# Separable convolution as 128-row products of four shifts in column tiles, and a wavelet stage shared between VectorE and GpSimd

**Profile.** How to read it: one execution, slowest core, us unless ns; L and a number is a source line. 1 busy time by engine, 2 the same in 40 slices (tenths; PEclk the granted TensorE clock), 3 DMA queues, 4 the chain that set the end, 5 groups by cost and what they waited for, 6 DMA issues and landing times.

```text
span 540.6 us, 7538 instructions; the slowest of 8 cores (530.5 to 540.6 us)
## 1 busy us (share of the span) xinstructions
PE 429.8 (80%) x2545; PEld 312.8 (58%) x2545; DVE 376.0 (70%) x855; ACT 239.7 (44%) x494; POOL 162.5 (30%) x206
## 2 busy tenths in 40 slices
PE   3379899989898898899987879977528473885997
PEld 3243346459675666576775668877513162453896
DVE  4899735756486577867759888979377887873432
ACT  3445541143155356778666113142247690661331
POOL 5110111512024200532551975769411161000100
PEclk9656869788869699999997979999876867767799
DMA  5400004654856624550045358263005300600000
GB/s 131 104 5 1 0 0 129 209 171 144 270 172 207 180 68 129 148 149 3 2 127 148 123 159 285 82 212 133 0 1 160 74 0 5 173 0 2 0 2 16
DMA packets 36146, 52.97 MB, mean 98 GB/s; under 512 B 6374, under 2 KB 32060, under 8 KB 35084
## 3 DMA queue, kind: packets, MB, share of 16 engines
q1 hardware_dynamic: 34108, 48.95, 30.8%
q10 hardware_dynamic: 2000, 3.54, 2.1%
HBM read 37.42 MB, written 12.44 MB: 92 GB/s over the span
## 4 chain that ended last, share of the span: by engine, by line
PE 46%; DVE 23%; SPq 8%; POOL 7%; ACT 6%; issue 5%; DMA 4%; ACTq 0%; DVEq 0%; POOLq 0%
PE ps L1208 6%; PE ps L1283 4%; PE ps L1223 4%; PE ps L1554 3%; SPq L614 3%; PE ps L1544 3%; PE ps L1266 3%; PE ps L1049 2%; DVE arena L2510 2%; PE ps L1148 2%; PE ps L1306 2%; SPq L602 2%; SPq L626 2%; PE ps L1019 2%; PE ps L988 1%
## 5 line engine op out<-in xcount | busy, mean ns | idle before, releaser
L2007 DVE TENSOR_REDUCE nmx<-ps 128x2 f32<-128x512 f32 x96 | 63.3, 679 | 31.5 <-PE ps L988 31.1
L1578 ACT ACTIVATE arena<-ps 128x512 f32<-128x512 f32 x96 | 56.0, 588 | 51.4 <-PE ps L1006 50.8
L988 PE MATMUL ps<-k_slot,q_slot 112*128 112x256 f32 x192 | 46.8, 334 | 3.2 <-ACT arena L1714 1.9
L1006 PE MATMUL ps<-q_slot,k_slot 114*128 114x256 f32 x192 | 45.7, 324 | 3.8 <-DMA q_slot<-nmx_rows 2.9
L988 PEld LDWEIGHTS ps<-k_slot,q_slot 112*128 112x128 f32 x192 | 33.4, 213 | 12.2 <-issue 4.7
L888 POOL TENSOR_TENSOR arena<-arena 96x256 f32<-96x256 f32 x30 | 22.7, 790 | 54.1 <-ACT arena L1759 54.1
L1208 PE MATMUL ps<-arena,wqkv 96*96 96x512 f32 x64 | 37.1, 739 | 2.1 <-ACT arena L1649 2.1
L1006 PEld LDWEIGHTS ps<-q_slot,k_slot 114*128 114x128 f32 x192 | 32.4, 208 | 9.7 <-ACT arena L1578 4.8
L2371 DVE TENSOR_TENSOR arena<-arena 128x1728 f32<-128x1728 f32 x16 | 34.1, 2151 | 0.0
L1019 PE MATMUL ps<-arena 128*17 128x256 f32 x384 | 27.1, 402 | 0.0
L1759 ACT ACTIVATE arena<-arena,dw_sb 96x256 f32<-96x256 f32 x60 | 26.6, 498 | 0.3 <-POOL arena L895 0.3
(11 more groups left out here) (356 smaller groups left out, 1049.2 us busy)
## 6 DMA issues: line engine op xcount, KB each, us to landing
arena<-v_rows SPq DMA_DIRECT2D x16, 864.0 KB, 6.2
q_slot<-scr_q_top SPq DMA_DIRECT2D x12, 192.0 KB, 4.4
k_slot<-scr_k_top SPq DMA_DIRECT2D x12, 192.0 KB, 3.7
arena<-in_L_ffn_w_dram SPq DMA_DIRECT2D x1, 2304.0 KB, 13.1
q_slot<-arena SPq DMA_DIRECT2D x18, 96.0 KB, 2.7
res<-in_x_dram SPq DMA_DIRECT2D x4, 384.0 KB, 6.7
v_rows<-arena SPq DMA_DIRECT2D x8, 192.0 KB, 2.0
arena<-in_L_ffn_w_dram SPq DMA_DIRECT2D x1, 1536.0 KB, 8.2
```

Source lines behind the costliest of these rows:

```text
L988: last = nc.tensor.matmul(ps[:, SCORE_BANKS[j % 3], st * S:(st + 1) * S], q[0:-2, st * P:(st + 1) * P], k[0:-2, :], start=True, stop=True)
L1006: last = nc.tensor.matmul(ps[:, 2 + i % 2, tt * S:(tt + 1) * S], k[:, tt * P:(tt + 1) * P], q[:, :], start=True, stop=True)
L1578: nc.scalar.activation(probs[:, i % 8, :], ps[:, 2 + i % 2, :], ACT.Exp).then_inc(a.p_ready, 1)
L2007: vec.tensor_reduce(mine, ps[:, SCORE_BANKS[j % 3], :].rearrange("p (t s) -> p t s", s=S), AX, ALU.max, negate=True).then_inc(a.mx_ready, 1)
```

**Timings so far.**

| what | value |
|---|---|
| time, median of 3 runs | 540.9 us (540.38 to 542.39) |
| the profiled execution's own time and span (slowest core) | 540.6 us |
| spans of the eight cores | 530.5 to 540.6 us |
| busy: PE, DVE, ACT, POOL | 429.8, 376.0, 239.7, 162.5 us |
| share of the chain of waits: PE, DVE, SPq, POOL, ACT | 46%, 23%, 8%, 7%, 6% |
| 300 to 350 us: PE, DVE, ACT, POOL busy | 44.66, 42.27, 7.38, 36.93 us |
| 1x1 products of the wavelet stage (L1148), TensorE | 17.6 us, 32 instructions |
| their eviction on ScalarE (L1675) | 6.2 us, 8 of 774 ns |
| GpSimd adding two 96x512 fp32 operands (L846) | 1270 ns each |
| tap products on ScalarE (L1759) | 26.6 us, 60 of 498 ns |
| tap sums on GpSimd (L888, L892, L895) | 22.7, 7.2, 7.1 us |

**Computes.**

```python
# wavelet layer (x1..x4: the pixels of each 2x2 square, halved)
LL = x1 + x2 + x3 + x4;  HL = -x1 - x2 + x3 + x4
LH = -x1 + x2 - x3 + x4; HH = x1 - x2 - x3 + x4
gate = jax.nn.sigmoid(jnp.einsum('bgihw,goi->bgohw', hg, gw) + gb)   # hg: HL, LH, HH
he = (hg * gate).reshape(b, c3, h, w)
y1 = (LL - HLe - LHe + HHe) / 2   # y2, y3, y4 with other signs
out = jnp.einsum('bchw,oc->bohw', out, zc_w) + zc_b.reshape(1, -1, 1, 1)
return jnp.transpose(out, (0, 2, 3, 1)) * scale        # then x = x + this

# mixer: separable convolution over tokens, K = 9 taps, 12 groups of 16 channels
dw = jax.lax.conv_general_dilated(x, dw_w, window_strides=(1,), padding=[(PAD, PAD)], feature_group_count=d, ...)
pw = jnp.einsum('bhil,hoi->bhol', dwg, pw_w).reshape(b, d, l) + pw_b[None, :, None]
conv_attn = pw.transpose(0, 2, 1) * query
```

**Change tried.** The convolution: for every batch ScalarE's queue stores the padded query to a scratch `x_cols` in six pieces and reads it back as `shifted`, in which 128 partitions hold 32 channels at four shifts. TensorE then takes three products (taps 0 to 3, 4 to 7, and 8) for each 32 channels, in three column tiles at output partitions 0, 32 and 64. The weights for it come from 24 small products ahead of the gate products and from GpSimd. The tap products, the tap sums and the merged weights on VectorE go. The hooks' steps and the order in `SLIDING` follow: two table entries `columns` and `spread` are new, `point` takes the place of `part`.

The wavelet stage: GpSimd takes the row differences and, of the inverse, the last quarter of the rows. ScalarE adds the bias to the input ahead of the products, and VectorE scales the product out of PSUM and adds it in one instruction.

```diff
-    SPREAD, SPREAD_BATCHES = 6, 5
+    SHIFTS, QUAD = 4, 32
+    TAP_AT = (0, 4, 5)
...
-        pw_t = sb("pw_t", [CH, KC, CH])
-        merged = sb("merged", [CH, KC, KW - SPREAD, CH])
-        dw_sb = sb("dw_sb", [CH, KC, KW])
+        pw_rep = sb("pw_rep", [P, C // QUAD, QUAD])
+        conv_w = sb("conv_w", [P, len(TAP_AT), C // QUAD, QUAD])
+        dw_rep = sb("dw_rep", [P, C // QUAD, KW])
...
+        SHIFTED = SP_ - SHIFTS + 1
+        XS = C // QUAD * SP_
+        shifted = [view(at + i * XS, P, [C // QUAD, SP_]) for i in range(2)]
+        qpad = view(at + 2 * XS, CH + 1, [KC, NB, SP_])
+        catt = view(at + 2 * XS + SW, CH + 1, [KC, TOK])
...
-        TAPS_AT = 45
+        STORE_COLS, LOAD_COLS = 1, 4
         NORM_AT, TURN_AT = (42, 54, 66, 78, 90, 98, 104), (43, 55, 67, 79, 91, 101)
-        POINT_AT, GATE_AT = (64, 76, 88, 100, 109), (65, 77, 89, 101)
-        PART_AT = (107,)
-        TAP_ADDS = KC * SPREAD // 2 + 2 * KC
+        POINT_AT, GATE_AT = (52, 64, 76, 88, 100, 109), (53, 65, 77, 89, 101)
 
         LAST_STEP = NB * NH + TAIL
         KERN_AT, MAXIMA_AT, EXPONENTS_AT, WEIGHTS_AT = (85, 103), (86, 105), (87, 106), (89, 108)
         VALUES_AT = (84, 87, 92, 98)
         HALVES_AT = (92, 95, 101, 104)
-        MERGE_AT = (90,)
-        CONV_PARTS = 3
-        CONV_BANK, KERN_BANK, VALUES_BANK, FINAL_BANK = {4: 7, 5: 4, 6: 7, 7: 4}, 0, 1, 6
+        CONV_BANK, KERN_BANK, VALUES_BANK, FINAL_BANK = {5: 7, 6: 4, 7: 7}, 0, 1, 6
...
+        for n in range(SHIFTS):
+            loads.append((dw_rep[n * QUAD:(n + 1) * QUAD, :, 0:KW - n],
+                          dap("L2_attn_dw_w", n, [[KW, QUAD], [QUAD * KW, C // QUAD], [1, KW - n]])))
...
+        DVE_ROWS, POOL_ROWS = slice(0, WAVE_ROWS * 3 // 4), slice(WAVE_ROWS * 3 // 4, WAVE_ROWS)
+
+        POOL_STEPS = (("power", 0), ("differences", 0), ("power", 1), ("differences", 1), ("pixels", 0), ("pixels", 1), ("power", 2), ("power", 3))
...
+            def row_differences(half):
+
+                pool.wait_ge(wave_ready, wave_step(half, "normed"))
+                pool.wait_ge(kc1_normed, half + 1)
+                xr = wave_rows(half)
+                pool.tensor_tensor(wave_sums(hdif, half), xr[:, :, :, 1, :], xr[:, :, :, 0, :], ALU.subtract).then_inc(front_pool, 1)
+
+            def inverse(half):
+
+                pool.wait_ge(gate_ready, 6 * (half + 1))
+                pool.wait_ge(wave_ready, wave_step(half, "differences"))
+                ll, hl, lh, hh = (wave_band(bands, half, POOL_ROWS)[:, i] for i in range(4))
+                cl, ch, dl, dh = (wave_band(comb4, half, POOL_ROWS)[:, i] for i in range(4))
+                details = wave_band(bands, half, POOL_ROWS)[:, 1:4]
+                step(pool.tensor_tensor(details, details, wave_band(gates, half, POOL_ROWS), ALU.mult))
+                pool.tensor_tensor(cl, ll, hl, ALU.subtract)
+                pool.tensor_tensor(ch, ll, hl, ALU.add)
+                pool.tensor_tensor(dl, lh, hh, ALU.subtract)
+                step(pool.tensor_tensor(dh, lh, hh, ALU.add))
+                yr = wave_pixels(half)
+                for f, (a, b) in enumerate(((cl, dl), (ch, dh))):
+                    a, b = (t.rearrange("p k (r w) -> p k r w", w=IMG // 2) for t in (a, b))
+                    for e, op in ((0, ALU.subtract), (1, ALU.add)):
+                        last = pool.tensor_tensor(yr[:, :, POOL_ROWS, e, :, f], a, b, op)
+                last.then_inc(front_pool, 1)
...
+            row_differences(1)
+            inverse(0)
+            inverse(1)
...
-            for kc in range(KC):
-                for k in range(SPREAD, KW):
-                    pool.tensor_scalar(merged[:, kc, k - SPREAD, :], pw_t[:, kc, :], dw_sb[:, kc, k:k + 1], None, ALU.mult)
+            pool.wait_ge(prep_ready, N_PREP)
+            for g, k in enumerate(TAP_AT[:2]):
+                step(pool.tensor_tensor(conv_w[:, g, :, :], pw_rep[:, :, :], dw_rep[:, :, k:k + 1].to_broadcast([P, C // QUAD, QUAD]), ALU.mult))
+            step(pool.memset(conv_w[:, 2, :, :], 0.0))
+            last_quad = slice(P - QUAD, P)
+            step(pool.tensor_tensor(conv_w[last_quad, 2, :, :], pw_rep[last_quad, :, :],
+                                    dw_rep[last_quad, :, TAP_AT[2]:TAP_AT[2] + 1].to_broadcast([QUAD, C // QUAD, QUAD]), ALU.mult))
...
-            def add_taps(b):
-
...
-
-            for b in range(SPREAD_BATCHES):
-                add_taps(b)
...
+            for u in range(C // QUAD):
+                kc, t = divmod(u, CH // QUAD)
+                mine = slice(t * QUAD, (t + 1) * QUAD)
+                for n in range(SHIFTS):
+                    last = nc.tensor.matmul(ps[n * QUAD:(n + 1) * QUAD, REP_BANK, u * QUAD:(u + 1) * QUAD],
+                                            pw_blk[:, kc, :, :].rearrange("p n d -> p (n d)")[:, mine], ident[0:CH, mine],
+                                            start=True, stop=True, tile_position=(0, n * QUAD))
+            last.then_inc(front_tr, 1)
...
-                pe.wait_ge(band_ready, half + 1)
                 after(pe, gate_ready, 6 * half)
                 for i in range(6):
+                    pe.wait_ge(wave_ready, wave_step(half, "sums" if i < 2 else "differences"))
...
-            def pointwise(b):
+            def convolve(b):
 
 
                 pe.wait_ge(sp_ones, 1)
-                pe.wait_ge(sp_depth, TAP_ADDS * (b + 1))
-                if b in CONV_BANK:
+                pe.wait_ge(cols_loaded[b % 2], 16 * (b // 2 + 1))
+                if b not in CONV_BANK:
+                    pe.wait_ge(att.added, b + 3)
+                    pe.wait_ge(ln2.ut_ready, ln2.first + b + 3)
+                elif CONV_BANK[b] == 4:
+                    pe.wait_ge(att.o_copied, 3 * NB)
+                else:
                     pe.wait_ge(att.mx_ready, NB * NH)
-                else:
-                    pe.wait_ge(att.added, b + 4)
-                    pe.wait_ge(ln2.ut_ready, ln2.first + b + 4)
+                    pe.wait_ge(sp_ca, b - 1)
                 for kc in range(KC):
...
+                    for g, at in enumerate(TAP_AT):
+                        for t in range(CH // QUAD):
+                            u = kc * CH // QUAD + t
+                            last = nc.tensor.matmul(ps[t * QUAD:(t + 1) * QUAD, CONV_BANK.get(b, 6), kc * S:(kc + 1) * S], conv_w[:, g, u, :],
+                                                    shifted[b % 2][:, u, at:at + S], start=g == 0, stop=g == len(TAP_AT) - 1,
+                                                    tile_position=(0, t * QUAD))
                 last.then_inc(sp_conv, 1)
-
-            def convolve(what):
-
-                b, part = what
...
+            def bias_units(units):
+
+                for u in units:
+                    nb, oc = divmod(u, KC)
+                    x_u = x_t[:, oc, nb * BLK:(nb + 1) * BLK]
+                    nc.scalar.activation(x_u, x_u, ACT.Identity, bias=zc_bs[:, oc:oc + 1]).then_inc(x_biased, 1)
 
             for n in range(12):
                 half, i = divmod(n, 6)
+                if n == 6:
+                    act.wait_ge(const_ready, 3)
+                    act.wait_ge(wave_ready, wave_step(1, "normed"))
+                    act.wait_ge(kc1_normed, 2)
+                    bias_units(range(4))
...
-            act.wait_ge(const_ready, 3)
-            for u in range(8):
-                nb, oc = divmod(u, KC)
-                act.wait_ge(zc_mm, u + 1)
-                nc.scalar.activation(ztmp[:, oc, nb * BLK:(nb + 1) * BLK], ps[0:CH, u, :], ACT.Identity,
-                                     bias=zc_bs[:, oc:oc + 1], scale=zc_half[:, 0:1]).then_inc(zc_scaled, 1)
...
-            def multiply_taps(b, n):
-
-                if b >= SPREAD_BATCHES:
-                    return
-                if n == 0:
...
+            def store_columns(b):
+
+                act.wait_ge(ln2.ut_ready, ln2.first + b + 3)
                 for kc in range(KC):
-                    last = nc.scalar.activation(taps[:, kc, n, :], qpad[0:CH, kc, b, n:n + S], ACT.Identity, scale=dw_sb[:, kc, n:n + 1])
-                if n == SPREAD - 1:
-                    last.then_inc(sp_taps, 1)
+                    for t in range(CH // QUAD):
+                        act.dma_start(bass.AP(x_cols.tensor, b * C * SP_ + (kc * (CH // QUAD) + t) * SP_, [[C // QUAD * SP_, QUAD], [1, SP_]]),
+                                      qpad[t * QUAD:(t + 1) * QUAD, kc, b, :]).then_inc(cols_stored, 16)
+
+            def load_columns(b):
+
+                act.wait_ge(cols_stored, 16 * C // QUAD * (b + 1))
+                after(act, sp_conv, b - 1)
+                width = C // QUAD * SP_ - SHIFTS + 1
+                act.dma_start(shifted[b % 2][:, :, :].rearrange("p u s -> p (u s)")[:, 0:width],
+                              bass.AP(x_cols.tensor, b * C * SP_, [[1, SHIFTS], [C // QUAD * SP_, QUAD], [1, width]]))\
+                   .then_inc(cols_loaded[b % 2], 16)
...
-            def row_pairs(half):
```

(149 more changed lines are left out.)

45 lines of the change are left out of this document (19 added, 26 removed).

**Forecast.** TensorE, busy for 80% of the span and holding most of the chain of waits, was taken to decide the time. Gains of 3 (wavelet) and 9 (convolution) less 2 (ScalarE's queue) gave 10 us, so 531 us, range 521 to 541.

**After the run.** The edit cost 19.9% of the run time.

The changed kernel takes 647.7 us (median of 4 runs, 643.15 to 652.46) against 540.6 us (median of 4): a ratio of 1.199, interval 1.1905 to 1.2075. The forecast was 531 us.

A forecast was written before the change was run, and what follows sets the result against it.

The forecast's parts named there:

- ScalarE's queue: ScalarE's DMA issues: seven more a batch, six in a row delaying exponentials 3.7 us, partly covered; charged 2 us over the loop.
- The products in column tiles: Convolution on TensorE: three tiles side by side, 94 ns an instruction, 3.4 us a batch; 13 us in batches 5-7, credited 9.
- The wavelet stage: Row differences and a quarter of inverse to GpSimd, earlier 1x1 products about 2 us, ScalarE eviction 0.8 us: 3 us off.
- The strongest way to end slower: Convolution's three tiles do not overlap: 288 instructions take 63 us, 17 us more, about 550 us; chance of slower 0.10.

**Why the prediction was wrong.**

The forecast was 531 us, 10 us faster; the change took 647.7 us, 107 us slower. The main cause is the load that reads the padded query back from memory at four shifts, once a batch. TensorE stood still ahead of the convolution for 100.9 us, in eight waits of up to 19.7 us. The forecast charged that transfer with the 0.6 us of its issue and with nothing for its duration. The diff had the outermost dimension of 4 in plain sight, and 790 KB a batch, which in the first batch TensorE wanted 3.8 us after the issue, belong in the sum at whatever speed.

The loss taken apart, each run against the next (medians; the interval of each ratio to the kernel before is some 4 us either way). In the second to the fourth kernel the convolution does not read the shifted query that its weights need, so they serve for the time alone:

| what the kernel does | us | step |
|---|---|---|
| the change as it is | 647.7 | |
| its load with the 32 channels outermost and not the 4 shifts, same bytes | 580.2 | -67.6 |
| no load, TensorE does not wait for it and reads a constant | 552.3 | -27.9 |
| no stores either | 534.1 | -18.2 |
| the kernel before | 540.4 | |

**Four of sixteen engines: 67.6 us.** With the shifts, of which there are four, outermost the load runs alone at a DMA share of 0.26, a quarter of the sixteen engines, and 83 GB/s; with the channels outermost and the same bytes it reaches 294 GB/s. The Trainium skill says so in "DMA: Bandwidth & Descriptors", section "Rules for kernel authors": a DMA goes to at most as many engines as its outermost dimension has entries when that is under 16, "e.g. a leading zero-stride broadcast of c copies". The trace agrees, with its share of 0.26. Cut into four loads that keep the changed kernel's layout, each with 32 channels outermost, it gives back 58.7 us.

**The load on all engines: 27.9 us.** Even then 32.5 us of waits stay in five of the eight batches, where the load meets SyncE's loads, of the slots in the loop of heads and of value rows and weights behind it. In the first batch the DMA share is 0.84 to 1.06 over nearly all of the 8.35 us that TensorE waits for it. Spreading it does not create bandwidth, and the list of steps issues it too close to its use. In the longest wait, 11.79 us, it is issued only 3.9 us after TensorE has run out of work, because its stores had to land first. The Trainium skill, in "DMA: Bandwidth & Descriptors", section "Issuing engines are not separate DMA queues", has the DMAs of all issuing engines on the same 16 DMA engines; the trace agrees, as ScalarE's load and SyncE's loads together fill them. Whether an issue a batch earlier would hide it was not tried.

**ScalarE's queue: 18.2 us, not 2.** The forecast said that six stores in a row hold up three heads' exponentials and that the score banks cover most of it. Without the load, the chain has the issues for 4% of 551 us and the wait for the stores to land for 3%. The stores take 0.3 to 1.3 us each to issue, and most of the 48 are on the path; behind the loop of heads the chain then waits 7.04, 6.28 and 3.76 us for them to land, waits that were not in the sum at all. Three more issues a batch, with the load cut in four, cost 8.9 us again (589.1 against 580.2 us).

**The products in column tiles: right in size.** The step was that three tiles run side by side at an estimated 94 ns an instruction, 3.4 us a batch, for a gain of 9 us. At the full granted clock 36 instructions take 2.72 us, 76 ns each. With no transfers the convolution is busy for 26.6 us in all, 92 ns an instruction. The 46 us that the forecast set against it are the sum of three groups that overlap; at its own 0.22 us for each of the 188 instructions it is 41 us, so the products took 15 to 19 us less of TensorE. The kernel with no transfers, wavelet half included, is 6.3 us faster than the one before; adding the 3.4 us that the wavelet half costs by itself puts the convolution's half without its transfers at about 10 us, and adding the 7.6 us that it costs beside the changed convolution at 14; both are estimates from two differences. They hold what ScalarE and GpSimd no longer do as well, and in which batches the gain lies was not isolated. In the change as it is, part of this was given back: TensorE came out of its waits at a granted clock of 0.50, and 36 instructions took 4.3 to 5.0 us.

**The wavelet stage: the wrong sign.** The step was a gain of 3 us, because GpSimd takes over VectorE's row differences and a quarter of the inverse. Alone on the kernel before it made it 3.4 us slower (ratio 1.0063, 1.002 to 1.0107), and beside the changed convolution 7.6 us (589.1 against 581.5 us). The forecast took VectorE's instructions at the length that they have when GpSimd is idle. A 96x512 subtract of 0.68 us took 2.75 us while GpSimd worked at a 96x1024 one, and ended 0.55 us after GpSimd's did; the next took 1.48 us, and then 0.93 us each. In the inverse eight pixel sums took 4.49 us in place of 2.77, though GpSimd had taken over part of their rows. So the 1x1 products started 4.55 us later, and the first projection product 4 us later; the same 4 us show with the wavelet half alone. The Trainium skill has this in "SBUF — State Buffer", section "SBUF: two separate sides": a VectorE instruction with two inputs in SBUF and a GpSimd one that reads SBUF take a shared port pair in turn, and "the other fully blocks". The trace agrees on VectorE's side, in the 0.55 us after GpSimd's end, and on GpSimd's: its difference, begun 0.05 us after a VectorE row sum of 1.22 us, took 3.41 us where the first half's took 2.37.

**The strongest way to end slower** was put in the wrong place: tiles that do not overlap, at 550 us. They do overlap. Its 63 us were set against 46; at the same 0.22 us the kernel before has 41 us, so the rival was worth 22 us and not 17. What the forecast had least looked at, a round trip through memory between two engines in every batch, had no rival of its own, and the range of 521 to 541 us was drawn as if only known terms could miss.

**What to carry to other kernels.**

- Price every new transfer on the way from a producer to its consumer: its bytes, its duration beside the transfers that are already there, and the time from issue to use. Removing 15 to 19 us of products and 27 us of ScalarE's work was worth about 10 to 14 us; the transfer that made it possible cost over 110 us.
- Read the outermost dimension of each DMA pattern. Here a DMA share that stood at a quarter while everything waited was one transfer on four engines; swapping two dimensions, or cutting the transfer along the short one, gave back 59 to 68 us.
- Work moved from VectorE to GpSimd within one stretch is not taken off it when both read SBUF: look whether VectorE's instructions keep their length beside GpSimd's.

**What the runs showed of the hardware.**

- A load of 790 KB with 4 in its outermost dimension held the DMA share at 0.26 and 83 GB/s; with 32 there, alone, it reached 294 GB/s.
- A VectorE subtract of two SBUF operands took 2.75 us in place of 0.68 us beside GpSimd's subtract, and the one after it 1.48 us; each ended 0.54 to 0.55 us after the GpSimd instruction beside it.
- Three column tiles of 128 x 32 ran 36 fp32 instructions in 2.72 us, 76 ns each, though each lasts 379 ns; in the attention, four tiles of 128 x 17 ran 16 instructions in 0.99 us at the same clock, 62 ns each.
- After an idle stretch of 8 to 15 us TensorE's granted clock was 0.50 (1.2 GHz), and the 36 instructions took 4.68 and 5.34 us, against 2.72 us at 1.00.
- Stores of 33 KB took 0.44 us each to issue back to back on ScalarE's queue, and up to 1.3 us at other times.
